# Sixteen unused products on TensorE ahead of the first block of the second mixture of experts

## The edit

TensorE, once the attention has been added to all batches, waits until ScalarE has made the high parts of both first weights (`w_high` at 2), and makes 16 products of a part of the first weights with itself, 128x128 by 128x512, into PSUM bank 0. Nothing reads them. Then the blocks begin as before.

```diff
             pe.wait_ge(sem("att_add"), NB)
+            pe.wait_ge(sem("w_high"), 2)
+            for j in range(16):
+                nc.tensor.matmul(bank[0][:, :], w1h0[:, 0, 0:P], w1h0[:, 0, 0:4 * P], start=(j == 0), stop=(j == 15))
             for e in range(E):
                 for jb in range(4):
                     block2(e, None, e % 2, jb, e == E - 1 and jb == 3)
```

## The program it belongs to

```python
N = B * S                                   # 8192 rows, M = 256
capacity = int(CAP_FACTOR * K * N // E)     # 2048 rows for each of E = 8 experts, K = 2
logits = xt @ wg
topv, topi = jax.lax.top_k(jax.nn.softmax(logits, axis=-1), K)
...
disp = disp.at[topi, pos_c].add(xk)         # rows sorted to their experts
h = jax.nn.relu(jnp.einsum('ecm,emh->ech', disp, w1) + b1[:, None, :])   # H = 1024
y = jnp.einsum('ech,ehm->ecm', h, w2) + b2[:, None, :]
out = jnp.sum(gate[..., None] * y[topi, pos_c], axis=1)
...
x = x + attention(xn) + out
```

## Baseline

| | |
|---|---|
| median of 3 runs | 1564.04 us (1560.18 to 1567.31) |
| profiled execution, own time | 1567.04 us |
| its span in the trace | 1565.4 us |
| TensorE (PE) busy | 1447.3 us, 92% of the span |
| weight loads (PEld) | 1235.1 us, 79% |
| VectorE (DVE) busy | 1061.7 us, 68% |
| ScalarE (ACT) busy | 634.9 us, 41% |
| GpSimd (POOL) busy | 849.8 us, 54% |
| mean granted TensorE clock | 0.954 of full speed |
| chain that ended last, largest lines | PE L1419 23%, PE L1406 23% |

### One profiled run, no edit

How to read it: one execution, slowest core, us unless ns; L and a number is a source line. 1 busy time by engine, 2 the same in 40 slices (tenths; PEclk the granted TensorE clock), 3 DMA queues, 4 the chain that set the end, 5 groups by cost and what they waited for, 6 DMA issues and landing times.

```text
span 1565.4 us, 34406 instructions
## 1 busy us (share of the span) xinstructions
PE 1447.3 (92%) x11142; PEld 1235.1 (79%) x11144; DVE 1061.7 (68%) x2605; ACT 634.9 (41%) x1442; POOL 849.8 (54%) x789
## 2 busy tenths in 40 slices
PE   6788899999999989998639999999999999999996
PEld 6677888777777766666428899889988989988995
DVE  5665112257777667888777777869786786977763
ACT  4855113346666557776423222322322332232231
POOL 2117776446666633777744645555564555646432
PEclk8999669999999999999869999999999999999998
DMA  6623759965555544667386534353442434345310
GB/s 189 232 88 107 215 155 279 239 196 166 194 183 177 182 160 152 229 210 225 134 236 153 114 72 112 72 102 78 103 97 63 90 81 116 81 98 116 69 47 36
DMA packets 233761, 220.95 MB, mean 141 GB/s; under 512 B 111564, under 2 KB 191572, under 8 KB 233640
## 3 DMA queue, kind: packets, MB, share of 16 engines
q1 hardware_dynamic: 188360, 118.63, 30.1%
q0 software_dynamic: 41168, 100.43, 19.9%
q10 hardware_dynamic: 4112, 0.26, 0.2%
HBM read 133.14 MB, written 87.84 MB: 141 GB/s over the span
## 4 chain that ended last, share of the span: by engine, by line
PE 51%; DVE 8%; issue 2%; ACT 1%; DMA 0%; POOL 0%; DVEq 0%; SPq 0%; ACTq 0%; POOLq 0%
PE bank L1419 23%; PE bank L1406 23%; DVE xn L1847 2%; PE bank L1312 1%; PE bank L1307 1%; DVE yb L1858 1%; DVE est L1818 1%; PE bank L1295 1%; DVE yb L1873 1%; PE bank L1321 1%; PE bank L1360 1%; DMA yl<-expert_rows 0%; PE bank L1286 0%; DVE oh L1888 0%; DVE qa L1885 0%
## 5 line engine op out<-in xcount | busy, mean ns | idle before, releaser
L994 ACT ACTIVATE hf<-bank,b1c 128x512 f32<-128x512 f32 x256 | 176.3, 689 | 448.6 <-PE bank L1406 356.2
L1419 PE MATMUL bank<-w2h,hTl 128*128 128x256 f32 x1024 | 290.4, 284 | 0.0
L1419 PE MATMUL bank<-w2l,hTh 128*128 128x256 f32 x1024 | 290.3, 284 | 0.0
L1419 PE MATMUL bank<-w2h,hTh 128*128 128x256 f32 x1024 | 290.3, 284 | 0.0
L2008 DVE TENSOR_TENSOR hTl<-hf,hTh 128x512 fp32r<-128x512 f32 x256 | 238.8, 933 | 8.8
L706 POOL DMA_INDIRECT out_dram<-fp,idxu x128 | 132.3, 1034 | 187.5 <-DVEq L2024 156.1
L698 POOL DMA_INDIRECT fp<-out_dram,idxu x128 | 144.0, 1125 | 161.6 <-issue 99.8
L1406 PE MATMUL bank<-fTh,w1h 128*128 128x512 f32 x512 | 206.3, 403 | 27.0 <-DVE fTl L1999 24.8
L1406 PE MATMUL bank<-fTl,w1h 128*128 128x512 f32 x512 | 203.7, 398 | 0.0
L608 POOL DMA_INDIRECT expert_rows<-ey,eidx x136 | 143.7, 1057 | 109.3 <-DVE ey L1774 72.3
L1406 PE MATMUL bank<-fTh,w1l 128*128 128x512 f32 x512 | 202.6, 396 | 0.0
(11 more groups left out here) (299 smaller groups left out, 2604.9 us busy)
## 6 DMA issues: line engine op xcount, KB each, us to landing
er<-dispatched SPq DMA_DIRECT2D x34, 518.0 KB
th<-conv_kernels SPq DMA_DIRECT2D x32, 512.0 KB, 5.8
yl<-expert_rows SPq DMA_DIRECT2D x16, 1024.0 KB, 7.7
fq<-dispatched SPq DMA_DIRECT2D x128, 128.0 KB, 3.8
turned_rows<-xt SPq DMA_DIRECT2D x32, 256.0 KB, 2.4
xr<-in_L_attn_x_dram SPq DMA_DIRECT2D x16, 512.0 KB, 4.0
out_dram<-yb SPq DMA_DIRECT2D x8, 1024.0 KB, 7.0
wr<-in_L_ffn_w_dram POOLq DMA_DIRECT2D x14, 512.0 KB, 6.8
```

Source lines behind the costliest of these rows:

```text
L994: nc.scalar.activation(hf[:, j % 2, :], bank[2 + j % 2][:, :], ACT.Relu, bias=b1c[:, ds(e, 1), j]).then_inc(sem("hf"), 1)
L1419: last = nc.tensor.matmul(o, x, y[r][:, j, :], start=(j == 0 and i == 0 and a % 2 == 0), stop=(j == HK - 1 and i == 2), skip_group_check=True)
```

## Forecast, written ahead of the run

It took VectorE to bound the kernel up to the first block and TensorE from there. A gain of 2.7 us less 1.1 given back made 1.6 us, giving 1562.4 us, between 1558.0 and 1566.5.

## Measured

Run time stayed within half a per cent, down by 0.32%.

Over 20 runs of each, the changed kernel takes 1556.6 us (1551.01 to 1564.13) and the kernel before 1562.64 us (1558.08 to 1567.31). The ratio is 0.9968, 95% interval 0.9956 to 0.998: faster by 0.3%, about 5 us by this ratio and 6.0 us by the two medians. The profiled execution took 1553.16 us, with a span of 1551.5 us and a mean granted clock of 0.963.

The account below looks back on a forecast made before the run.

Parts of the forecast that it names:

- The cold start: TensorE's first block of the second MoE: thirteen steps at 0.437 us instead of 0.233, so warming it saves about 2.7 us.
- The sum: The prediction's addition for the whole kernel: 2.7 us gained less 1.1 us given back, 1.6 us or 0.1% faster.
- The products would fit into the wait, and the clock would hold: Before the first block: 16 unused products need at most 7.0 us, end by 816.9; clock stays up 1.5 us more.
- The give-back of 1.1 us: After block 0: VectorE's bias step stays at 843.51, so TensorE waits about 1.1 us for block 1's hidden values.
- The rival: Ahead of the products, from the experiments: the longer program speeds that part too, gaining 5 us or more; no chance given.
- The forecast within 0.5%: Whole kernel: the time changes by no more than 0.5% either way; chance 0.93.
- The way to slower: Seven experts: shifted blocks against GpSimd's weight splits, about 2 us each, 14 us, giving 1576 us; chance of over 0.5% slower 0.04.

## Review

### Why the prediction was too small and its range missed

**Main cause.** TensorE is the path from the first block of the second MoE on, and in the kernel before it began that block at half clock. The sixteen unused products take up the slow start while TensorE waits anyway, so the block's first 48 products took 11.44 us instead of 14.03. Counted from the end of the attention additions to the end of those products, three traces with the sixteen products show 19.18, 19.20 and 19.18 us, and three without a warm start (the kernel before, the products issued too early, only four of them) 21.96, 21.86 and 21.75. That is 2.6 to 2.8 of the some 5 us measured. It lasts to the end of the program, as TensorE's next groups follow without a gap: from the additions' end to the last instruction the three warm traces took 751.0, 753.9 and 751.7 us, the three cold ones 755.6, 755.2 and 756.3; of this spread 1.5 us is a wait much later on, told below. With the products moved ahead of the wait the kernel took 0.9995 of the time before (0.9978 to 1.0013), with four products 1.0008 (0.9995 to 1.0021): with the clock back at half, or not yet raised, no gain is measured. Where the other 2 us or so come from is not shown.

**The cold start, put at 2.7 us.** Right. The sum took thirteen slow steps of 0.437 us from product to product, against 0.233. Measured: 2.6 us on the 48 products, and 0.15 us more because the first product follows the low part of the rows after 0.10 and not 0.26 us. This shorter step came with four cold products too (0.11 us), so it is not the clock's doing.

**The products would fit into the wait, and the clock would hold.** Right. It was said that even all cold they end by 816.9, ahead of the rows of the first block. In the three traces of the changed kernel they took 5.37, 6.59 and 6.80 us, against 7.0 if all are cold, and left 2.3, 1.1 and 0.9 us. The granted clock, once up, stayed at 1.00 until the block began; the prediction had argued so from a stretch of 6 us that kept 1.00 with TensorE busy for 2.97 of it. The spread of these lengths is that of the moment at which the clock rose: 3.2 us after the first product in one trace, 5.7 and 6.2 in the others, after 7, 13 and 14 slow steps. The Trainium skill (TensorE: Matmul & The Clock Gate, section "What's actually happening") calls the number of slow products run-variable; these three traces agree.

**The give-back of 1.1 us: a step that failed.** VectorE's bias step of the first block adds the weighted bias to the output rows that GpSimd has gathered, ahead of TensorE's results of the block. The prediction let it stand still, at 33.71 us after the additions, since its gathered rows are late, and made TensorE wait 1.1 us for the hidden values behind it. In the three traces of the changed kernel that step ended at 30.80, 31.48 and 31.92 us, and no gap appeared: the second block's 48 products took 11.19, 11.19 and 11.21 us. The time was one trace's value for a chain of stores and gathers that differs from run to run: with the clock at half it ended at 29.28 us in the kernel with the early products and at 34.00 in the one with four. So it moves without the change; whether the change moves it too, six traces don't tell. Nor was it seen whether a wait of 1.1 us would come with the step at 33.71; in one trace it ended 1.2 us behind TensorE's results, and that cost 0.02 us. One row was taken as fixed that was a sample.

**The start of the sum.** The sum began at 1564.04 us, the median of three runs. Over 20 runs the kernel before took 1562.64 us, and in two other sets 1561.71 and 1562.08. That is 1.4 of the 5.8 us by which the forecast of 1562.4 lies above 1556.6. The give-back is another 1.1. Without both the sum would have given 1559.9 us, still 3.3 too much but inside the range, whose lower end was 1558.0.

**What put the time below the range stays open.** The prediction put at nothing whatever lies outside the first block, and its range left little room for it. The three comparisons gave 0.9968 (0.9956 to 0.998), 0.9985 (0.9967 to 1.0004) and 0.9967 (0.9951 to 0.9983), by the ratios 5.0, 2.3 and 5.2 us. What the traces show at the change is 2.8 us, 0.9982: inside the second and third interval, just outside the first.

Behind the first block nothing was found that goes with the change. Among six traces one difference of 1.5 us lies at a wait of TensorE of 2.2 to 3.0 us inside the fifth expert: the 24 products after it took 7.40, 7.29 and 7.41 us where the clock fell and 5.88, 5.88 and 5.87 where it did not. It fell in the kernel before, in the one with four products and in one run of the changed kernel, and held in the two other runs of that and in the one with early products, so it does not go with the change as far as six traces tell.

Ahead of the change the traces differ by more than the whole gain: the additions ended at 800.6, 801.4 and 806.2 us in the three traces of the changed kernel, at 809.8 in the kernel before, 805.3 with the early products and 805.2 with four. In the first 80 us the mean granted clock was 0.96, 0.96 and 0.91 in the first three and 0.89 in each of the others. The rival, that a longer program helps there, is not borne out: the kernel with the products early has as many instructions as the changed one, a clock of 0.89 there and no measured gain. But that the changed kernel's three traces had the higher clock by chance alone is not shown either.

**The forecast within 0.5%.** It held: -0.3%. The way to slower, 1576 us by waits of about 2 us in each of seven experts as shifted blocks meet the weight splits on GpSimd, did not show: behind the first block TensorE waited 2.2 us once in the second MoE before and 2.2 us once after.

### What to carry to other kernels

When the engine that sets the path begins a long stretch after a wait, look at the granted clock of its first products: the difference between its first group and a later one of the same shape (here 14.03 against 11.19 us) is about all that warming it can give there. Unused products helped here where they lasted until the clock rose and ended 0.9 to 2.3 us before the real ones; four, or sixteen that ended 21 us too early, gave nothing. For a change worth 0.2%, compare stretches that begin and end at the same instruction, over several traces, and treat a DMA chain's end in one trace as a sample.

### What the runs showed of the hardware that was not expected

The same wait can drop the clock or not. At waits for the hidden values of 2.2, 3.0 and 2.4 us in the fifth expert the clock fell to half, at waits of 2.2, 2.7 and 2.5 us in the same place it did not; it is worth 1.5 us. Through nearly all of each wait the granted clock was still 1.00: in these three traces it fell 0.3 us after the products had begun again, 1.1 us after and 0.3 us before. The start of the program shows more of such spread: in the first 80 us the mean granted clock was 0.89 in the trace before and 0.96 in the first one after, with the same instructions, and 88 us in, 5.6 us lay between them.

The pace of the products is 0.427 us a step at half clock and 0.233 at full, a ratio of 1.83 and not 2. The Trainium skill (TensorE: Matmul & The Clock Gate, section "Back-to-back issue gap") has 512 / 1.2 GHz, 427 ns, for the slow step, which the traces meet, and about 216 ns for the fast one as an isolated gap; here, with a weight load for each product and fp32r operands, 233 ns are measured, and the measurement decides. That is why the slow start cost 2.6 us rather than half of its 5.7: twelve steps at 0.427 and not 0.233 make 2.3 us, and the first step, 0.562 us cold and 0.307 warm, makes the rest.
